# An attention and expert kernel: another PSUM bank, another engine and another order for the softmax inverse sums

## What was changed

The spread inverse sums get bank 5 (INV_BANK); the four scores of a step rotate through the three banks 2 to 4, so a score waits for the mask of the score three before it. VectorE copies the inverse sums out of PSUM (inside `normalise_out`) in ScalarE's place; the constant scale is applied once to Wout by GpSimd. TensorE makes all four scores first, then the projection, then the spread inverse sums, then `attend`, then the queries. VectorE's order within a step changes too: `normalise_out` is a step later and stands behind the first two masks, the bias of the first two tiles stands ahead of the third mask, and `invert` behind the fourth.

```diff
-        OUT_BANK, SCORE_BANK, AV_BANK, Q_BANK = 0, 2, 6, 7
+        OUT_BANK, SCORE_BANK, INV_BANK, AV_BANK, Q_BANK = 0, 2, 5, 6, 7
+        SCORE_BANKS = 3
...
+            pool.wait_ge(s_wo, 16)
+            pool.wait_ge(s_range, 3)
+            pool.tensor_scalar(wo_s[:, :, :], wo_s[:, :, :], range_v[:, 7:8], None, ALU.mult).then_inc(s_woscaled, 1)
...
-            def take_inverse(i):
-
-                act.wait_ge(s_rb, i + 1)
-                if i:
-                    act.wait_ge(s_ao, i)
-                act.activation(rinv_sb[:, :], ps[:, Q_BANK, 0:S], ACT.Copy, scale=range_v[:, 7:8]).then_inc(s_rbsb, 1)
...
                 split_high(i, 0)
-                if i >= 2:
-                    take_inverse(i - 2)
                 exp(i, 2)
...
-                three(ps[:, SCORE_BANK + t, :], q_hi[:, head, at:at + P], q_lo[:, head, at:at + P],
+                three(ps[:, SCORE_BANK + (i * TILES + t) % SCORE_BANKS, :], q_hi[:, head, at:at + P], q_lo[:, head, at:at + P],
...
             def spread_inverse(i):
 
                 pe.wait_ge(s_rinv, i + 1)
-                pe.wait_ge(s_qlo, min(i + 5, STEPS))
                 if i:
                     pe.wait_ge(s_rbsb, i)
...
-                        mm = pe.matmul(ps[head * DH:(head + 1) * DH, Q_BANK, qt * P:(qt + 1) * P],
+                        mm = pe.matmul(ps[head * DH:(head + 1) * DH, INV_BANK, qt * P:(qt + 1) * P],
...
-                pe.wait_ge(s_masked, (i - 1) * TILES + t + 1)
-                scores(i % B, t)
+                pe.wait_ge(s_masked, i * TILES + t + 1 - SCORE_BANKS)
+                scores(i, t)
 
             for i in range(1, STEPS + 2):
                 if i < STEPS:
-                    score_step(i, 0)
-                    score_step(i, 1)
+                    for t in range(TILES):
+                        score_step(i, t)
+                if i >= 3:
+                    project(i - 3)
                 if i >= 2:
                     spread_inverse(i - 2)
-                if i >= 3:
-                    project(i - 3)
-                if i < STEPS:
-                    score_step(i, 2)
-                    score_step(i, 3)
-                if i >= 2:
                     attend(i - 2)
                 if i <= STEPS - B:
                     pe.wait_ge(s_qlo, i + 3)
-                    if i >= 2:
-                        pe.wait_ge(s_rbsb, i - 1)
                     queries((i + 3) // B, (i - 1) % B)
...
             def normalise_out(i):
 
+                dve.wait_ge(s_rb, i + 1)
+                if i:
+                    dve.wait_ge(s_ao, i)
+                dve.tensor_copy(rinv_sb[:, :], ps[:, INV_BANK, 0:S]).then_inc(s_rbsb, 1)
                 dve.wait_ge(s_av, i + 1)
...
             for i in range(1, STEPS):
                 mask_scores(i, 0)
                 mask_scores(i, 1)
+                if i >= 3:
+                    normalise_out(i - 3)
+                shift_range(i, 0)
+                mask_scores(i, 2)
+                mask_scores(i, 3)
                 invert(i - 1)
-                mask_scores(i, 2)
-                shift_range(i, 0)
-                mask_scores(i, 3)
                 shift_range(i, 2)
                 if i <= STEPS - B:
                     q_low(i + 3, (i - 1) % B)
-                if i >= 2:
-                    normalise_out(i - 2)
+            normalise_out(STEPS - 3)
             invert(STEPS - 1)
             normalise_out(STEPS - 2)
```

More of the change, by code:

```diff
@@ L247, in xattn_moe @@
         s_phi_act, s_phi_pool, s_plo = sem("s_phi_act"), sem("s_phi_pool"), sem("s_plo")
-        s_av, s_rb, s_rbsb, s_ao, s_wout = sem("s_av"), sem("s_rb"), sem("s_rbsb"), sem("s_ao"), sem("s_wout")
+        s_av, s_rb, s_rbsb, s_ao, s_wout, s_woscaled = (sem("s_av"), sem("s_rb"), sem("s_rbsb"), sem("s_ao"), sem("s_wout"),
+                                                       sem("s_woscaled"))
         s_q, s_qhi, s_qlo = sem("s_q"), sem("s_qhi"), sem("s_qlo")
@@ L608, in _ @@
             act.activation(cols[:, 0:1], ident[:, 0:1], ACT.Sqrt).then_inc(s_table, 1)
-            take_inverse(STEPS - 2)
             evac_out(0)
-            take_inverse(STEPS - 1)
             root2(0, 0)
@@ L757, in queries, with scores @@
                       kv_hi[:, rows, S:2 * S], kv_lo[:, rows, S:2 * S]).then_inc(s_q, 1)
-            def scores(b, t):
+            def scores(i, t):
+                b = i % B
                 head, qt = t // QT, t % QT
                 at = b * S + qt * P
-                three(ps[:, SCORE_BANK + t, :], q_hi[:, head, at:at + P], q_lo[:, head, at:at + P],
+                three(ps[:, SCORE_BANK + (i * TILES + t) % SCORE_BANKS, :], q_hi[:, head, at:at + P], q_lo[:, head, at:at + P],
                       kv_hi[:, b, :], kv_lo[:, b, :]).then_inc(s_score, 1)
@@ L790, in _ @@
                         pe.wait_ge(s_qlo, 4)
+                    if n >= SCORE_BANKS:
+                        pe.wait_ge(s_masked, n + 1 - SCORE_BANKS)
                     scores(0, n)
@@ L833, in turn_out @@
                 pe.wait_ge(s_outT, half + 1)
-                if half == 0:
-                    pe.wait_ge(s_rbsb, STEPS)
                 for j in range(4):
@@ L841, in _ @@
             pe.wait_ge(s_vlo, CHUNKS)
-            pe.wait_ge(s_wo, 16)
+            pe.wait_ge(s_woscaled, 1)
             for n in range(2):
@@ L881, in _ @@
             pe.transpose(ps[:, AV_BANK, 0:E], cent[:, :], ident[0:E, 0:E]).then_inc(s_cent, 1)
-            turn_out(1, SCORE_BANK + 3)
+            turn_out(1, INV_BANK)
             def turn_input(half):
@@ L1156, in mask_scores @@
                 dve.sem_inc(s_held, 1)
-                return dve.tensor_tensor_reduce(sc[:, t, :], ps[:, SCORE_BANK + t, :],
+                return dve.tensor_tensor_reduce(sc[:, t, :], ps[:, SCORE_BANK + (i * TILES + t) % SCORE_BANKS, :],
                                                 mask_add[:, i % B, :], -SCALE, -LEAST, ALU.add, ALU.min,
@@ L1214, in _ @@
                     shift_range(0, n)
-            turned = [[ps[:, bank, j * P:(j + 1) * P] for j in range(4)] for bank in (Q_BANK, SCORE_BANK + 3)]
+            turned = [[ps[:, bank, j * P:(j + 1) * P] for j in range(4)] for bank in (Q_BANK, INV_BANK)]
             def variances(n):
```

## The computation

```python
q = jnp.einsum('bnd,de->bne', ln, Wq)                # ln: context, normalised
kv = jnp.einsum('bnd,de->bne', jnp.concatenate([xn, ln], axis=1), Wkv)
...
sim = jnp.einsum('bhid,bhjd->bhij', q * scale, k)    # 256 queries x 512 keys a head
attn = jax.nn.softmax(jnp.where(full_mask, sim, max_neg), axis=-1)
out = jnp.einsum('bhij,bhjd->bhid', attn, v)
out = jnp.einsum('bne,ed->bnd', out.reshape(b, m, INNER), Wout)
return layer_norm(out, g_o, b_o)
...
x = x + xattn(ctx_1024, layernorm(x)); x = x + ffn(layernorm(x))
```

## Baseline

| | |
|---|---|
| time, median of 3 runs (range) | 476.85 us (475.48 to 478.0) |
| profiled execution: time, span | 475.22 us, 473.2 us |
| TensorE busy | 364.5 us (77% of the span) |
| VectorE busy | 270.1 us (57%) |
| ScalarE busy | 274.9 us (58%) |
| GpSimd busy | 268.3 us (57%) |
| DMA share, 90 to 297.8 us | 0.73 to 0.80 |
| TensorE's granted clock, 90 to 297.8 us | 1.00 of full speed |

### Its profile

One profiled execution on the slowest core, in us unless ns is written; L12 is line 12 of the kernel. 1 busy time (PEld: TensorE's weight loads), 2 busy tenths in 40 slices (PEclk: granted clock), 3 DMA queues, 4 the chain that ended last, 5 costly groups with the idle time before them and its releaser, 6 DMA issues.

```text
span 473.2 us, 7526 instructions
## 1 busy us (share of the span) xinstructions
PE 364.5 (77%) x2225; PEld 266.9 (56%) x2225; DVE 270.1 (57%) x700; ACT 274.9 (58%) x539; POOL 268.3 (57%) x345
## 2 busy tenths in 40 slices
PE   3679768777678677776786776795338999999996
PEld 2558445555556555555565555573226677777774
DVE  2889755435345354354453453562387877777885
ACT  3777964564654645646546556476046766666681
POOL 3120427577576675675765766777122377776782
PEclk9999998999999999999999999998556999999999
DMA  8100227966969876977868767779400000000001
GB/s 234 44 1 1 44 44 134 175 109 123 174 113 130 160 130 116 162 128 135 155 123 143 146 127 132 156 131 192 101 1 0 2 0 0 0 0 0 1 0 45
DMA packets 154914, 42.77 MB, mean 90 GB/s; under 512 B 144768, under 2 KB 154496, under 8 KB 154880
## 3 DMA queue, kind: packets, MB, share of 16 engines
q1 hardware_dynamic: 154448, 40.78, 46.6%
q10 hardware_dynamic: 432, 1.57, 1.0%
HBM read 8.26 MB, written 0.52 MB: 19 GB/s over the span
## 4 chain that ended last, share of the span: by engine, by line
PE 54%; issue 16%; ACT 12%; DVE 8%; DMA 5%; POOL 3%; DVEq 0%; SPq 0%; ACTq 0%; POOLq 0%
PE ps L709 15%; PE ps L711 13%; PE ps L710 13%; PE ps L819 4%; PE ps L828 4%; ACT prob L543 3%; DMA pT<-p 3%; PE ps L939 3%; ACT rinv_sb L558 3%; POOL p L388 2%; DMA tok<-in_ctx 2%; DVE v L1195 2%; ACT v L571 1%; ACT p L551 1%; ACT sel L619 1%
## 5 line engine op out<-in xcount | busy, mean ns | idle before, releaser
L388 POOL TENSOR_TENSOR p<-prob,p 128x512 f16<-128x512 f32 x128 | 147.4, 1162 | 114.2 <-ACT p L551 114.2
L543 ACT ACTIVATE prob<-sc,p_bias 128x512 f32<-128x512 f32 x128 | 91.2, 712 | 116.0 <-DVE p_bias L1166 116.0
L1157 DVE CUSTOM_DVE_ANT_0 sc<-ps,mask_add 128x512 f32<-128x512 f32 x128 | 85.7, 687 | 21.9 <-PE ps L711 21.7
L1187 DVE TENSOR_TENSOR q_lo<-ps,q_hi 128x512 fp32r<-128x512 f32 x32 | 22.1, 690 | 112.8 <-ACT q_hi L563 112.8
L709 PE MATMUL ps<-kv_hi,q_hi 128*128 128x512 f32 x128 | 56.8, 443 | 0.0
L804 PE MATMUL ps<-pT,v 128*64 128x256 f16 x768 | 49.6, 280 | 7.0 <-DMA pT<-p 7.0
L804 PEld LDWEIGHTS ps<-pT,v 128*64 128x64 f16 x768 | 40.7, 112 | 19.3 <-issue 19.2
L711 PE MATMUL ps<-kv_hi,q_lo 128*128 128x512 f32 x128 | 50.8, 397 | 0.0
L710 PE MATMUL ps<-kv_lo,q_hi 128*128 128x512 f32 x128 | 50.4, 394 | 0.0
L1344 DVE TENSOR_TENSOR h<-h,ps 128x1024 f32<-128x1024 f32 (+1 forms) x32 | 39.1, 1221 | 18.9 <-PE ps L939 17.6
L709 PE MATMUL ps<-kv_hi,w_all 128*128 128x512 f32 x32 | 14.6, 456 | 38.4 <-ACT rinv_sb L558 38.4
(11 more groups left out here) (192 smaller groups left out, 755.4 us busy)
## 6 DMA issues: line engine op xcount, KB each, us to landing
pT<-p SPq DMA_TRANSPOSE x128, 3.2
wup_s<-in_L_ffn_W_up SPq DMA_DIRECT2D x8, 256.0 KB, 3.4
wdn_s<-in_L_ffn_W_down SPq DMA_DIRECT2D x8, 256.0 KB, 3.8
wkv_s<-in_L_xattn_Wkv ACTq DMA_DIRECT2D x2, 512.0 KB, 6.9
x_in<-in_x SPq DMA_DIRECT2D x2, 256.0 KB, 7.9
wq_s<-in_L_xattn_Wq ACTq DMA_DIRECT2D x1, 512.0 KB, 7.4
tok<-in_ctx SPq DMA_DIRECT2D x4, 128.0 KB, 8.0
wo_s<-in_L_xattn_Wout SPq DMA_DIRECT2D x1, 512.0 KB, 5.2
```

What stands on the lines that cost most here:

```text
L388: pool.tensor_tensor(p16[:, t, 1, :], prob[:, t, :], p16[:, t, 0, :], ALU.subtract).then_inc(s_plo, 1)
L543: act.activation(prob[:, t, :], sc[:, t, :], ACT.Exp, bias=p_bias[:, t:t + 1], scale=-1.0, accum_out=p_sum[:, i % 2, t:t + 1]).then_inc(s_ ...
L1157: return dve.tensor_tensor_reduce(sc[:, t, :], ps[:, SCORE_BANK + t, :], mask_add[:, i % B, :], -SCALE, -LEAST, ALU.add, ALU.min, neg_max[ ...
```

## Expected

The loop between VectorE and ScalarE was taken to bind: ScalarE's about 4.4 us and VectorE's 3.0 us make a turn of about 7.4 us, 1.2 less; over 27 turns 33 us, giving 444 us, range 437 to 455.

## Timing with the edit

The kernel now needs 4.4% less time.

| | before | after |
|---|---|---|
| time, median (range) | 476.71 us (475.48 to 478.0) | 455.6 us (455.38 to 456.86) |
| profiled execution's time, span | 475.22, 473.2 us | 455.38, 453.4 us |
| turn of the loop in the middle | 8.65 us | 7.92 us |

The ratio is 0.9562, 95% interval 0.9531 to 0.9593: 21 us faster, where 33 were forecast. The measured time lies 0.6 us above the forecast range.

What follows compares the result with a forecast made beforehand.

Steps and rivals of the forecast that it cites:

- The first exponential needs the low query half, two masks, the copy, the multiplication and the bias: VectorE's part of the middle loop after the change: these steps ahead of the first exponential sum to 3.0 us.
- A second loop, GpSimd's split and the transposing DMA, stays below: Middle of the kernel: this loop could set a floor, but was expected below the turn; late transpose wait only 0.33 us.
- The change takes the 0.45 us copy off ScalarE: Middle loop: without the inverse copy ScalarE's part falls from 4.84 to about 4.4 us; VectorE's copy was taken as 0.41.
- The third mask and the wait for TensorE leave the loop: VectorE's part of the middle loop: the third mask and the 0.66 us wait for TensorE no longer count in it.
- Tail and opening change by under a microsecond: Start and end of the kernel, outside the middle loop: each was claimed to change by under a microsecond.
- Three score banks make each of the two first masks wait for TensorE: Slower case, middle loop: each waits 0.66 us, third mask keeps its place, kernel ends near 493 us; chance of slower 0.03.

## Review

### Why the prediction was right in its direction and wrong in its size

In the middle of the kernel VectorE and ScalarE hand one loop back and forth; a turn runs from one low query half on VectorE to the next, and there are 27. The bias is a tensor_scalar of VectorE on 128 x 2 numbers, which the first exponential of a step waits for. The splits are GpSimd's four subtractions a step, which make the low fp16 halves of the exponentials.

The main cause of the gain: the bias of the first two tiles now stands ahead of the third mask on VectorE, so the third mask and VectorE's 0.66 us wait for TensorE left the loop between VectorE and ScalarE. That one line, moved in the kernel before, took 476.94 to 464.0 us, 13 of the 21 us; with the bias as a tensor_reduce, which GpSimd does not hold up, the moved line took 439.81 us. The tensor_reduce without the moved line took 474.6 us.

The main cause of the shortfall: in its new place this bias, a tensor_scalar from SBUF to SBUF, falls into GpSimd's splits and does not finish until the running GpSimd instruction ends. It takes 0.72 us instead of 0.17, the turn is 7.92 us instead of 7.35, and some 16 of the possible 37 us are lost. With a tensor_reduce in its place the changed kernel took 439.7 us instead of 455.6; with GpSimd's last two splits of a step cut in halves and VectorE untouched it took 447.42 us.

Point by point:

- "The first exponential needs the low query half, two masks, the copy, the multiplication and the bias, 0.69 + 0.69 + 0.69 + 0.41 + 0.41 + 0.13 = 3.0 us": this is the step that failed, and in it the last term, 0.13 us for the bias. It was taken from a place where GpSimd had just finished (187.18 us; the bias started at 187.39 us). In the new place it is ready at 183.92 us while a split runs to 184.61 us, and it measured 0.72 us. The place in the kernel before:

```profile
184.89 2.29 POOL L388 TENSOR_TENSOR p<-prob,p 128x512 f16<-128x512 f32 x2
...
187.39 0.17 DVE L1166 TENSOR_SCALAR p_bias<-neg_max 128x2 f32<-128x2 f32 x1
```

- With the tensor_reduce, which is about as short as assumed, the turn measured 7.35 us; 7.4 had been forecast. That it comes so close is in part luck, for other terms cancel: the low half and two masks took 1.82 us and not 2.07, the copy 0.52 us up to the multiplication and not 0.41, ScalarE's part 4.49 us and not 4.4.
- "A second loop, GpSimd's split and the transposing DMA, stays below": true of the transposes, for which GpSimd's casts waited 1.5 us in all between 60 and 320 us. But GpSimd's own part was not priced, and it set the floor: from its first split to the end of its last 5.75 us, then the bias, two exponentials and a split on ScalarE, 2.17 us, together 7.92 us, as measured. No term of the forecast had GpSimd hold VectorE up; at the bias this ties the one loop to the other.
- The trace before showed the hold-up in the last steps, where the bias took 0.57 us, from 314.09 to 314.66, beside two GpSimd casts that ended at 314.64 us:

```profile
314.09 0.57 DVE L1166 TENSOR_SCALAR p_bias<-neg_max 128x2 f32<-128x2 f32 x1
```

```profile
313.47 1.17 POOL L380 CAST p<-prob 128x512 f16<-128x512 f32 x2
```

- The Trainium skill, "SBUF — State Buffer", section "Who interferes with whom", says that VectorE and GpSimd share a port pair of SBUF as an exclusive lock held for a whole instruction, that tensor_scalar can need it, and that tensor_reduce on this chip does not. The trace agrees: bias and split end within 0.03 us of each other, and the tensor_reduce took 0.15 us beside a running split. That a port is the reason, no run here shows.
- "The change takes the 0.45 us copy off ScalarE" and puts 0.41 us on VectorE: in the loop between these two about even, as the terms said. ScalarE's part fell from 4.84 to 4.49 us, and on VectorE the copy takes 0.52 us up to the multiplication (183.06 to 183.58). With the copy back on ScalarE, without the scale that now lies in Wout, the kernel with the tensor_reduce took 435.25 instead of 439.7 us. In the loop through GpSimd, which binds the changed kernel as it is, the move helps, and the forecast had no term for that. With the moved line alone, ScalarE's copy delays its second split, GpSimd's second split waits 0.42 us for that, and the turn is 8.28 us; after the whole change GpSimd waits there no longer, and the turn is 7.92 us. 27 x 0.36 = 9.7 us is about the distance between 464.0 and 455.6 us. This is read from the rows; no run moves the copy alone beside the tensor_scalar.
- "The third mask and the wait for TensorE leave the loop": right. It needed neither the bank of its own nor TensorE's new order: with both as before, the moved line and the tensor_reduce gave 439.81 us, the whole change with the tensor_reduce 439.7 us. With ScalarE's copy kept, the rest of the change (bank, scale in Wout, the orders) is worth 4.6 us (435.25 against 439.81), which VectorE's copy gives back.
- "Tail and opening change by under a microsecond": about right, the tail is 1.0 us longer. From the last low query half to the end before took 473.2 - 304.85 = 168.35 us, after 453.4 - 284.03 = 169.37 us, and the first low half comes 0.45 us sooner.
- "Three score banks make each of the two first masks wait for TensorE", the slower way: it did not happen. Between 60 and 320 us VectorE waited for scores twice, 4.9 us in all; before it was 32 times, 21.7 us.

### What to carry to other kernels

When a small VectorE instruction moves to another place in a step, look at what GpSimd does at that time, not only at its duration in the old place. An instruction that is much longer than others of its line and ends with a GpSimd instruction was a wait here, though the profile counts it as busy. And where a change has many parts, first move the one line that takes work out of the loop. Here that line brought 13 of the 21 us by itself, and with a bias that GpSimd does not hold up as much as the whole change with the same bias.

### What the runs showed of the hardware

- A tensor_scalar on 128 x 2 fp32 numbers, 0.17 us by itself, took up to 1.14 us beside GpSimd, and finished 0.02 to 0.03 us behind the end of the GpSimd instruction, a subtraction or a cast. It gets in between two GpSimd instructions that follow each other at once, if it is already there: with the splits cut in halves it ended at the end of the third of four. Where it came just behind such a boundary (ready at 187.81 us, the fourth split running to 188.91 us), it took 1.13 us.
- A reciprocal of 128 x 4 numbers, a tensor_reduce to 128 x 2, and VectorE's copy of 128 x 256 numbers out of PSUM were not held up: 0.16 to 0.18, 0.14 to 0.16 and 0.41 to 0.42 us, with GpSimd busy or not.
- In the tail the same happens to a tensor_tensor with both inputs in SBUF, in the kernel before. On 128 x 4 numbers it took 1.84 us (the next of its kind 0.16 us) beside a GpSimd addition of 128 x 1024, and ended at 341.79 us, the addition at 341.78 us:

```profile
339.95 1.84 DVE L1048 TENSOR_TENSOR tmp<-rs 128x4 f32<-128x4 f32 x1
```

```profile
339.44 2.34 POOL L400 TENSOR_TENSOR x_res<-x_res,bo_row 128x1024 f32<-128x1024 f32 x1 [9.64 <-DMA wsd<-in_L_ffn_Ws_down]
```
